# Respreading layer-norm statistics over the attention steps, and an explicit order for the last four tiles

**Profile.** The page is one execution under the profiler, slowest core; times in us unless marked ns, Lnnn a source line. Parts: engine busy times, 40 slices in busy tenths (PEclk is TensorE's granted clock), DMA queues, the critical chain, the costliest instruction groups (busy, mean ns, idle before and its releaser), DMA issues.

```text
span 277.6 us, 13341 instructions
## 1 busy us (share of the span) xinstructions
PE 247.7 (89%) x5556; PEld 207.6 (75%) x5556; DVE 188.0 (68%) x669; ACT 162.9 (59%) x382; POOL 64.9 (23%) x210
## 2 busy tenths in 40 slices
PE   6766888889999999999998698599999999999993
PEld 6445665767777777877776565499999999999983
DVE  0565789888887888887876617867575766748420
ACT  2443646466667666676667133456666666666661
POOL 2007738059833223332233510000000000000000
PEclk9999799999999999999999979979999999999999
DMA  7620000000200011000200123212223223223352
GB/s 139 92 55 2 1 6 4 2 4 5 40 2 5 4 22 26 2 4 6 41 5 2 20 45 95 81 62 94 81 86 100 85 83 97 85 85 99 96 129 43
DMA packets 23910, 13.41 MB, mean 48 GB/s; under 512 B 19562, under 2 KB 19818, under 8 KB 23850
## 3 DMA queue, kind: packets, MB, share of 16 engines
q1 hardware_dynamic: 20682, 11.89, 16.4%
q10 hardware_dynamic: 3168, 0.66, 1.5%
HBM read 10.19 MB, written 2.34 MB: 45 GB/s over the span
## 4 chain that ended last, share of the span: by engine, by line
PE 73%; DVE 12%; POOL 5%; issue 5%; DMA 3%; ACT 1%; DVEq 0%; SPq 0%; ACTq 0%; POOLq 0%
PE psum L1183 14%; PE psum L1173 12%; PE psum L1094 9%; PE psum L1194 7%; PE psum L1043 5%; PE psum L1060 5%; PE psum L1083 4%; PE psum L1035 4%; PE psum L1024 3%; PE psum L1070 3%; PE psum L1156 3%; DMA X<-in_x 3%; PE psum L1048 1%; DVE mx L762 1%; DVE bst L697 1%
## 5 line engine op out<-in xcount | busy, mean ns | idle before, releaser
L620 ACT ACTIVATE wsT<-psum 128x384 f32<-128x384 f32 x96 | 40.2, 491 | 13.6 <-PE psum L1173 13.6
L1183 PE MATMUL psum<-wsT,win 128*64 128x80 f32 x1024 | 43.3, 238 | 0.4 <-ACT smp L626 0.4
L1183 PEld LDWEIGHTS psum<-wsT,win 128*64 128x64 f32 x1024 | 38.1, 139 | 5.7 <-ACT wsT L620 5.2
L1173 PE MATMUL psum<-ident,ws 128*128 128x128 f32 x288 | 38.7, 280 | 3.4 <-DVE ws L859 3.4
L856 DVE TENSOR_TENSOR ws<-tg 128x144 f32<-128x144 f32 (+2 forms) x192 | 37.3, 264 | 1.1 <-issue 1.1
L626 ACT ACTIVATE smp<-psum 128x320 f32<-128x320 f32 x64 | 24.5, 435 | 21.2 <-PE psum L1183 21.2
L1173 PEld LDWEIGHTS psum<-ident,ws 128*128 128x128 f32 x288 | 31.1, 141 | 6.0 <-DVE ws L859 2.8
L579 ACT ACTIVATE pr<-pr 128x512 f32<-128x512 f32 x32 | 20.2, 631 | 25.8 <-DVE pr L765 25.8
L1094 PE MATMUL psum<-xT,wqkg 64*128 64x128 f32 x384 | 30.9, 291 | 4.8 <-ACT vv L577 2.1
L873 DVE TENSOR_TENSOR SQ<-psum,Y 128x64 f32<-128x64 f32 x32 | 7.1, 223 | 35.7 <-PE psum L1194 35.7
L1094 PEld LDWEIGHTS psum<-xT,wqkg 64*128 64x128 f32 x384 | 25.4, 189 | 7.6 <-issue 6.6
(11 more groups left out here) (154 smaller groups left out, 390.4 us busy)
## 6 DMA issues: line engine op xcount, KB each, us to landing
win<-padded SPq DMA_DIRECT2D x32, 128.0 KB
win<-padded SPq DMA_DIRECT2D x32, 124.0 KB
out<-SQ SPq DMA_DIRECT2D x6, 128.0 KB, 4.0
padded<-X SPq DMA_DIRECT2D x42, 16.0 KB
X<-in_x SPq DMA_DIRECT2D x2, 256.0 KB, 5.6
X<-in_x ACTq DMA_DIRECT2D x2, 256.0 KB, 5.6
padded<-X SPq DMA_DIRECT2D x16, 14.0 KB
out<-SQ SPq DMA_DIRECT2D x2, 96.0 KB, 2.3
```

Of the source, the lines that this page charges most:

```text
L620: nc.scalar.activation(wsT[:, b, 3 * a:3 * a + 3].rearrange("s k t -> s (k t)"), bank[a][:, 0:3 * P], ACT.Copy).then_inc(S["wsT_ok"], 1)
L1173: i = nc.tensor.transpose(bank[k // 3][:, k % 3 * P:k % 3 * P + P], ws[:, b, k], ident[:])
L1183: i = nc.tensor.matmul(bank[3 + s_ // 4][C * g:C * g + C, 0:LO * 64].rearrange("c (k r n) -> c k r n", k=LO, r=2)[:, :, :, s_ % 4 * SH:s_ ...
```

**Starting point.**

| | us |
|---|---|
| median of 3 runs (279.05 to 279.82) | 279.17 |
| the profiled execution's own time | 279.35 |
| its span | 277.6 |
| PE busy | 247.7 (89%) |
| DVE busy | 188.0 (68%) |
| ACT busy | 162.9 (59%) |
| POOL busy | 64.9 (23%) |

**Computes.**

```
def reference(x, ...):                       # x: (1, 64, 64, 64) f32, N = L = C = 64
    x = x + attention(group_norm(x), ...)    # 32 groups over the whole image
    x = x + deformable_conv(group_norm(x), ...)
    return x

def attention(msa):                          # 8 heads of 32, over axis 1 for each column of axis 2
    mu = mean(msa, -1); var = mean(square(msa - mu), -1)
    x = (msa - mu) * rsqrt(var + 1e-5) * ln_g + ln_b
    q, k, v = x @ Wq / sqrt(32), x @ Wk, x @ Wv
    gate = sigmoid(x @ Wg + bg)
    out = gate * (softmax(q @ k.T) @ v)
    return out @ Wo + bo

def deformable_conv(x):                      # 3 x 3
    off = conv3x3(x, offset_kernel) + offset_bias
    # bilinear samples of x at the nine shifted places, times a sigmoid mask
    return samples @ kernel + bias
```

**Patch.** Four tiles' statistics, instead of two, are taken before the steps, and four instead of six in step 1. Those of tiles 8 to 19 are spread over the steps 3 to 7 (three, three, two, two, two), and those of tiles 20 to 31 over the steps 8 to 19, one in each. The roots' groups now end at tiles 8, 16, 24 and 32, and GpSimd's order of work follows. The common loop ends after 33 steps (LAST = 1), and what is left of the last four tiles is written out by hand on ScalarE, VectorE and TensorE; the image's second strip is copied by ScalarE instead of VectorE. The normalized tile xh stays on VectorE. In the diff, code that is only moved into a function is left out.

```diff
@@ -38,7 +38,7 @@
 TX, TY = 2 + 2 * REACH, SH + 2 * REACH
 LO = 5
 assert WH * WX * SH == P and WY <= WH * SH
-LAST = 5
+LAST = 1
 WARM_FIRST, WARM_AT, WARM_UP = (10, 0, 0, 14), 1, 8
 VW = DH + 1
@@ -220,12 +220,13 @@
                 body(t, t)
         N_W, N_SMALL, N_PAD = 14, 13, 2 * YB
-        PRE, PRE2 = 2, 8
+        PRE, PRE2 = 4, 8
         CHUNK = 4
-        STATS_AT = {3 + i: (j, j + CHUNK) for i, j in enumerate(range(PRE2, NT, CHUNK))}
-        ROOTS = (PRE, PRE2), (PRE2, NT // 2), (NT // 2, NT)
+
+        STATS_AT = {3: (8, 11), 4: (11, 14), 5: (14, 16), 6: (16, 18), 7: (18, 20)}
+        STATS_AT.update({j - 12: (j, j + 1) for j in range(20, NT)})
+        ROOTS = (PRE, PRE2), (PRE2, 16), (16, 24), (24, NT)
         RESULTS = 0, 8, 16, 24, 30, NT
-        TURN_AT, TURNED = NT + 1, (0, 8, 14, 15)
         STORED = 0, 8, 16, 24, NT - 1
         HATS = [(0, 2), (2, 4)] + [(j, j + 4) for j in range(4, NT, 4)]
         HALF = NT // 2
@@ -421,22 +422,18 @@
             roots(0)
             pool.wait_ge(S["small_in"], 16 * N_SMALL)
             pool.wait_ge(S["y0_ok"], 4)
+            ys(8)
+            ys(12)
             xbias(0)
-            ys(8)
+            ys(16)
             xbias(4)
-            ys(12)
+            ys(20)
             xbias(8)
-            ys(16)
+            roots(1)
+            ys(24)
             xbias(12)
-            ys(20)
-            roots(1)
+            ys(28)
             xbias(16)
-            ys(24)
-            xbias(20)
-            ys(28)
-            xbias(24)
-            xbias(28)
-            roots(2)
             pool.wait_ge(S["ident_ok"], 1)
@@ -459,6 +456,11 @@
             nc.gpsimd.tensor_scalar(kwd[:], kwd[:], 0.5, None, ALU.mult).then_inc(S["kwd_ok"], 1)
+            roots(2)
+            xbias(20)
+            xbias(24)
+            xbias(28)
+
             pool.wait_ge(S["x1_ok"], 1)
             nc.gpsimd.tensor_copy(x1sum[:, 0], X[:, slot(0)]).then_inc(S["x1sum_ok"], 1)
             nc.gpsimd.tensor_tensor(x1sum[:, 1], X[:, slot(0)], X[:, slot(0)], ALU.mult).then_inc(S["x1sum_ok"], 1)
@@ -476,6 +478,8 @@
             nc.gpsimd.tensor_tensor(Y[:, 0], X[:, slot(0)], biasb[:], ALU.add).then_inc(S["xbo_ok"], 1)
             for j in range(1, NT - 1):
+                if j == 12:
+                    roots(3)
                 add_tile(j)
                 if j == NT // 2:
                     nc.gpsimd.tensor_copy(edge[:, 0], X[:, slot(j)]).then_inc(S["edge_ok"], 1)
@@ -577,19 +581,18 @@
                     nc.scalar.activation(vv[:, j % 4, :, :, 0:DH], v_ps.rearrange("p l (hp d) -> p l hp d", d=DH), ACT.Copy).then_inc(S["v_ok"], 1)
                     act.wait_ge(S["sub_ok"], j + 1)
                     nc.scalar.activation(pr[:, b], pr[:, b], ACT.Exp, scale=DH ** -0.5).then_inc(S["P_ok"], 1)
-                if t == TURN_AT:
-                    nc.scalar.activation(warm[:], eps[:], ACT.Sqrt)
-                if t == TURN_AT + 1:
-                    turned(0)
-                if t == TURN_AT + 2:
-                    turned(2)
-
             def turned(i):
                 act.wait_ge(S["NT_ok"], i + 1)
                 to, of = image(i)
                 nc.scalar.activation(to, of, ACT.Copy).then_inc(S["nT_a"], 1)
             steps(act, body)
+            act.wait_ge(S["PT_ok"], NT)
+            nc.scalar.activation(pT[:, (NT - 1) % 2], pT_ps, ACT.Copy).then_inc(S["pT_ok"], 1)
+            nc.scalar.activation(warm[:], eps[:], ACT.Sqrt)
+            turned(0)
+            turned(1)
+            turned(2)
             act.wait_ge(S["last_T"], 1)
             nc.scalar.activation(img[:, HX - 1:HX + 1, 1:1 + N], bank[5][:, 384:512].rearrange("c (x n) -> c x n", n=N), ACT.Copy).then_inc(S["nT_a"], 1)
@@ -598,7 +601,7 @@
             act.wait_ge(S["varc_ok"], 1)
             nc.scalar.activation(root_c[:], var_c[:], ACT.Sqrt).then_inc(S["rootc_ok"], 1)
             act.wait_ge(S["mc_ok"], 1)
-            act.wait_ge(S["nT_d"], 2)
+            act.wait_ge(S["nT_d"], 1)
             for r in range(2):
                 rows_ = slice(C * r, C * r + C)
                 nc.scalar.activation(img[rows_, 1 - r:HX + 2 - r, 0:N + 2:N + 1], mean_c[rows_, 0:1].unsqueeze(2).to_broadcast([C, HX + 1, 2]),
@@ -724,30 +727,37 @@
             nc.vector.reciprocal(rstd[:, 0:PRE], lroot[:, 0:PRE]).then_inc(S["lstd_ok"], 1)
             dve.wait_ge(S["lstd_ok"], 1)
+            def gated(j):
+                dve.wait_ge(S["OT_ok"], j + 1)
+                dve.wait_ge(S["tg_ok"], 2 * j + 2)
+                past(dve, S["WO_ok"], j - 1)
+                nc.vector.scalar_tensor_tensor(og[:, j % 2].rearrange("p a t -> p (a t)"), tg[:, j].rearrange("p a t -> p (a t)"), 1.0,
+                                               oT_ps, ALU.add, ALU.mult).then_inc(S["og_ok"], 1)
+
+            def residual(j):
+                dve.wait_ge(S["WO_ok"], j + 1)
+                dve.wait_ge(S["xbias"], j // CHUNK + 1)
+                xj = X[:, slot(j)]
+                nc.vector.tensor_tensor(xj, y_ps, xj, ALU.add).then_inc(S["x1_ok"], 1)
+
+            def divided(j):
+                b = j % 2
+                dve.wait_ge(S["PV_ok"], j + 1)
+                past(dve, S["OT_ok"], j - 1)
+                o4 = o_ps.rearrange("p h (hp v) -> p h hp v", v=VW)
+                r4 = rden[:, b].rearrange("p (h hp) -> p h hp", h=2)
+                nc.vector.reciprocal(r4, o4[:, :, :, DH]).then_inc(S["rden_ok"], 1)
+                dve.wait_ge(S["rden_ok"], j + 1)
+                nc.vector.tensor_tensor(on[:, b].rearrange("p (hp h d) -> p h hp d", h=2, d=DH), o4[:, :, :, 0:DH],
+                                        r4.unsqueeze(3).to_broadcast([P, 2, HP, DH]), ALU.mult).then_inc(S["on_ok"], 1)
+
             def body(t, u):
                 if live(t, 0):
                     normed(t, u % 2)
                 if live(t, 4):
...
+                    gated(t - 4)
                 if live(t, 5):
...
+                    residual(t - 5)
                 if live(t, 0):
                     dve.wait_ge(S["T_ok"], t + 1)
                     past(dve, S["V_ok"], t - 3)
@@ -766,36 +776,35 @@
                                             mx[:, b].rearrange("p (h a) -> p h a", h=4).unsqueeze(3).to_broadcast([P, 4, 2, 64]),
                                             ALU.subtract).then_inc(S["sub_ok"], 1)
                 if live(t, 2):
...
+                    divided(t - 2)
                 if t in STATS_AT:
                     first, last = STATS_AT[t]
-                    n = (first - PRE2) // CHUNK
-                    dve.wait_ge(S["y_ok"], n + 1)
-                    layer_stats(n + 2, first, last)
-                if t == TURN_AT:
+                    dve.wait_ge(S["y_ok"], (last - 1 - PRE2) // CHUNK + 1)
+                    layer_stats(list(STATS_AT).index(t) + 2, first, last)
+                if t == 24:
                     dve.wait_ge(S["small_in"], 16 * N_SMALL)
                     nc.vector.tensor_reduce(wofsum[:], wof[:].rearrange("c k f -> c f k"), AX.X, ALU.add).then_inc(S["wofsum_ok"], 1)
-                if t == TURN_AT + 1:
...
-                    dve.wait_ge(S["NT_ok"], 2)
-                    to, of = image(1)
-                    nc.vector.tensor_copy(to, of).then_inc(S["nT_d"], 1)
             steps(dve, body)
...
+            gated(NT - 3)
+            residual(NT - 4)
+            gated(NT - 2)
+            residual(NT - 3)
+            divided(NT - 1)
+            residual(NT - 2)
+            gated(NT - 1)
+            residual(NT - 1)
+            dve.wait_ge(S["x1_ok"], NT)
+            nc.vector.tensor_tensor(x31sq[:], X[:, slot(NT - 1)], X[:, slot(NT - 1)], ALU.mult).then_inc(S["sq31_ok"], 1)
+            for q, of in enumerate((X[:, slot(NT - 1)], x31sq)):
+                e, o = pairs_summed(of)
+                if q:
+                    dve.wait_ge(S["sq31_ok"], 1)
+                nc.vector.tensor_tensor(x31g[:, q].rearrange("p (d g c) -> p d g c", d=2, c=CG), e, o, ALU.add).then_inc(S["x31g_ok"], 1)
+            dve.wait_ge(S["edge_T"], 1)
+            for side, x_, h in ((0, HX + 1, 0), (1, 0, 1)):
+                i = nc.vector.tensor_copy(img[C * side:C * side + C, x_, 1:1 + N], bank[7][C * side:C * side + C, 256 + 64 * h:256 + 64 * h + 64])
+            i.then_inc(S["edge_img"], 1)
             dve.wait_ge(S["NT_ok"], 4)
             to, of = image(3)
             nc.vector.tensor_copy(to[:, 0:6], of[:, 0:6]).then_inc(S["nT_d"], 1)
@@ -1014,34 +1023,50 @@
             pe.wait_ge(S["ab_ok"], 1)
             pe.wait_ge(S["w_in"], 16 * N_W)
+            def outputs_T(j):
+                pe.wait_ge(S["on_ok"], j + 1)
+                for a in range(2):
+                    i = nc.tensor.transpose(oT_ps[:, a * P:a * P + P], on[:, j % 2, a * P:a * P + P], ident[:])
+                i.then_inc(S["OT_ok"], 1)
+
+            def outputs(j):
+                pe.wait_ge(S["og_ok"], j + 1)
+                if j == 0:
+                    pe.wait_ge(S["small_in"], 16 * N_SMALL)
```

(67 more changed lines are left out.)

**Forecast.** VectorE was taken as the bound at the attention stage's head, TensorE as the pace later and at the end. Head -5.9, later steps +1.3, end -2.7 sum to -7.3 us: 271.9 us, range 269 to 275.5.

**Outcome.** Faster: a run takes 1.4% less time than it did.

The changed kernel takes 274.86 us (median of 274.45 to 276.36), the kernel before 279.11 us beside it: 4.25 us less, ratio 0.9856 with a 95% interval of 0.9819 to 0.9893. The forecast was 271.9 us: the direction was right and the time lies in the range, but 7.3 us were forecast. Single executions differ by one or two microseconds here: the profiled execution of the changed kernel took 276.36 us (span 274.6), so the two traces account for 3.0 us of the 4.25.

What follows compares the result with a forecast made beforehand.

Steps and rivals of the forecast that it cites:

- The end: End of the attention stage: tile 30's output follows the last value products at once, last transpose comes earlier; 2.7 us less.
- The head: Attention's start up to step 9: step 2 need not wait for roots, only about 13 tiles' statistics left; 5.9 us less.
- The later steps: After step 9, TensorE setting the pace: one tile's 0.34 us of statistics barely fits VectorE's idle time; 1.3 us charged.
- The two steps that also seed roots: Two later attention steps whose added work does not fit VectorE's idle time, by about 0.6 us each.
- The strongest way to the other side: Late steps and tail: twelve steps grow 0.6 us each, tail stalls TensorE, ending at 281 us; chance of slower 0.04.

**Why the prediction had the direction but not the size.**

**The main cause.** The kernel is faster because the last four tiles are written out by hand. With that part alone it took 275.26 us against 278.78 (ratio 0.9878, 0.9811 to 0.9945). With the other part, the spread statistics, alone it took 278.31 us (ratio 0.9983, 0.9941 to 1.0024), which is no measurable change. The whole change has 0.9856, or 4.25 us. The end was tested as one: which of its parts is needed, the order on TensorE or the strip that ScalarE copies, stays open.

**The end: right, a little too large.** The prediction had tile 30's output follow the last value products at once and the last transpose come 2.7 us earlier. It comes 4.06 instead of 6.38 us after those products, 2.3 us earlier. All five readable traces with the new end have 4.05 or 4.06 us there, and both with the old end 6.37 or 6.38. What ends last there was taken wrongly: not TensorE's queue of transposes but VectorE, with the square, the two sums (0.73 us together) and the edge copies of the last tile. Of the 3.5 us that the end alone is worth in time, the traces place 2.3 us there; the rest lies within the interval and is not attributed.

**The head: the first half right, the second the main miss.** The prediction had tile 2 normalized 2.2 us earlier, as it need not wait for GpSimd's roots; it is, 9.36 instead of 11.59 us after the first product for Y. It then had tile 9 normalized 28.7 us after tile 2, and that took 32.15 us. The step that failed is that VectorE alone sets the pace there. The wait for roots had covered eight warming matmuls on TensorE (products that nobody uses, to keep it busy; 2.05 us at full clock), and these now stand in front of tile 2's transpose. They also run at half clock now: in the kernel before, the clock fell only behind that transpose, from 27.4 to 30.8 us. The longer prelude (four tiles' statistics) leaves TensorE without work for 1.74 us, ahead of tile 0's transpose, instead of 1.07; the granted clock falls to 1.2 GHz at about 20 us and is back at 26.8; the warming matmuls take 3.78 us.

All three profiles with 1.74 us there (the changed kernel, the spread statistics alone, the late statistics left out) fell to half between 17.8 and 20 us. With six more warming matmuls in that gap (0.40 us left of it) the clock stayed at 2.4 GHz, and tile 9 came 29.61 us after tile 2 instead of 32.15: by these two traces 2.5 of the 3.45 us missed are clock. Of the other 0.9 us, 0.6 lie in step 2, which still took 4.08 us where 3.47 were forecast, the eight matmuls being in front of its transpose. In time that kernel (273.95 us, ratio 0.9815, 0.9775 to 0.9855) can't be told from the changed one. Taking the eight matmuls away instead brought nothing (ratio 0.9855 to the kernel before, as with them): the transpose came 1.94 us earlier, and in that trace, whose first warming was at half clock too, a later half clock lay over the products behind it.

The Trainium skill, page "TensorE: Matmul & The Clock Gate", section "What's actually happening", says that the clock has these two levels and that a monitor of TensorE (PE) sets it "based on how busy the PE has been recently". The rows agree as far as they go: with the gap filled the granted clock is 1.00 from 20 to 26 us, and 0.50 without. But an equal gap did not always bring the fall: with the end alone a wait of 1.53 us ahead of tile 2's transpose left the clock at full, where the kernel before fell after one of 1.51 us. What went before was not equal: with the end alone the clock had been at half from about 9 to 16 us already, before step 0.

**The later steps: the sign right, the price too low.** The prediction gave one tile's statistics 0.34 us, a share of steps with calls for four, let them fit into VectorE's 0.46 us of idle time, and charged 1.3 us for the rest. A lone tile takes 0.47 us (58.52 to 58.99), where four together took 1.05, or 0.26 each. A step of VectorE without statistics is 3.47 us long, a wait of 0.38 us for scores included; 3.47 + 0.47 = 3.94, above TensorE's 3.77, and the steps do measure 3.93. The stretch from tile 9 to tile 19 grew by 1.74 us, and step 19 from 3.77 to 4.42 us: 2.4 us, where 1.3 were charged. The two steps that also seed roots were sized well (4.43 and 4.42 us, 0.65 above 3.77, where 0.6 were charged for each); the other nine cost 1.1 us together, where almost nothing was charged. With the late statistics left out the stretch was 38.36 instead of 40.07 us; the time of that kernel (274.83 us, ratio 0.9882, 0.9801 to 0.9963) does not confirm it, as it is no shorter than the changed one's.

The difference lies in the dependence: four tiles' first instructions overlap (0.60 us for four, 0.22 for one), while a lone one bears by itself the wait for its result, which four share. The Trainium skill, page "VectorE: DVE Perf Modes", section "The DRAIN you can't avoid", says that the next operation does not start until the pipe is empty, but that one "that is not held starts earlier". The rows agree with it: three more independent instructions add 0.13 us each, and the dependent one starts 0.25 us after the first.

**Not foreseen:** the first part of the convolution took 6.53 us in the trace after and 7.97 before, where the clock was at half from about 160.5 to 164 us. With the end alone it took 7.91 us and with the statistics alone 7.0, both with half clock in it; in the four traces that have both parts of the change it took 6.3 to 6.8 us, at full clock. With one trace for each kernel it is not shown whether the change or the execution decides it. No term of the sum had these 1.44 of the traces' 3.0 us; so far as they are chance, it is luck that the time, 274.86 us, lies within a range that ends at 275.5.

**The strongest way to the other side** had each of the twelve late steps grow by 0.6 us and the tail stall TensorE. The late steps grew by about 0.17 us (1.74 us over ten), and the tail did not stall.

**What to carry to other kernels.**

A wait that a change removes may have covered work on another engine: before counting it as gained, read what that engine has queued in the same stretch, warming matmuls above all, and which clock it will have. Price a split of batched work by a lone call with the wait for its own result, and compare the whole step of the engine, its waits included, with the step of the engine that sets the pace, not only the idle time in front of one instruction. Writing out a pipeline's last steps by hand paid here (2.3 us in the traces) because the loop's order had put a whole step and eight transposes between the last product and what needed it.

**What the hardware showed unexpectedly.**

In five of the seven profiles that can be read the granted clock fell to 1.2 GHz between the steps 0 and 4, for 3.4 to 6.8 us, and where it fell decided its price: about 0.65 us over step 3 of the kernel before (5.38 us, against 4.73 us in the kernel with the end alone), 2.6 us over step 2 of the changed one (6.71 us, against 4.08 with the clock at full). In the other two it did not fall there, but with the end alone it was at half from about 9 to 16 us, before step 0, which made the first warming 5.13 us long instead of 3.34. Six warming matmuls more, 1.34 us of work in a gap that was there anyway, avoided the fall in the one profile taken.
